# Self-attention of a fused perceiver layer: scores between the two halves of the value products, one PSUM bank per token tile, two copies moved from VectorE to ScalarE

## The chip, the cores and the metric

The kernel runs on one core of one Trainium2 chip. The metric is device time in microseconds (us), the median of several executions; lower is better. The engines named below are TensorE (PE in the profile; its weight loads are PEld), VectorE (DVE), ScalarE (ACT), GpSimd (POOL) and SyncE (SP, which issues transfers). PSUM has 8 banks of 512 float32 per partition; the kernel calls it `PS`.

## The reference

The reference is a chain of six residual blocks on x of shape (8, 64, 256). The change is in the fifth, a self-attention with 16 heads of 16 columns over 64 tokens in each of 8 batches:

```
# x = x + _L1_attn_ref(_layernorm(x), W_qkv, W_proj, b_proj, ln_gamma, ln_beta, centers)
qkv = einsum('bnd,ed->bne', x, W_qkv).reshape(B, N, 3, H, hd).transpose(2, 0, 3, 1, 4)
q, k, v = qkv[0], qkv[1], qkv[2]
attn = einsum('bhnd,bhmd->bhnm', q, k) * hd ** -0.5
attn = softmax(attn, axis=-1)            # N = 64 < P + 1, so no spatial bias is added
out = einsum('bhnm,bhmd->bhnd', attn, v).transpose(0, 2, 1, 3).reshape(B, N, D)
out = einsum('bnd,ed->bne', out, W_proj) + b_proj
return out + layernorm(x) * ln_gamma + ln_beta
```

Before it come a cross-attention with bias, a linear attention, a dense feed-forward of 8 experts and a second cross-attention; behind it comes a routed feed-forward of 8 experts. Everything is float32.

## The kernel before

Each engine has its own hand-written program; nothing is scheduled automatically. The order on an engine is the order of the code, and engines meet at semaphores: `then_inc` on an instruction counts up when it ends, `wait_ge` holds an engine's queue. The 512 tokens are 4 tiles t of 128 (two batches each). The self-attention runs in these steps.

PE: the projections of queries and keys, `L1088`, go to banks 4 to 7 (`e_qk`). Then all value products, `L1095`: batches 0 to 3 into bank 0 and 4 to 7 into bank 1 (`e_v` counts the two halves). Then `scores(0)` to `scores(3)`, `L1108`: tiles 0 and 1 share banks 4 to 7, tiles 2 and 3 share banks 0 to 3, which hold the values, so that scores(2) waits until these are copied out (`e_vsb`, four copies). `turned(t)`, `L1128`, transposes the probabilities of tile t into two banks of 4 to 7. `weighted(t)` multiplies them with ones (`L1140`, the softmax sums) and with the values (`L1146`); before the change tiles 2n and 2n+1 share bank 2n for values and bank 2n+1 for sums. The order is turned 0, 1, 2, weighted 0, 1, turned 3, weighted 2, 3. Last the projection, `L1167`, into banks 4 to 7 (`e_out` per tile).

ACT: copies queries and keys out (`L1492`, `L1494`, `L1497`), then the lower 64 partitions of both value banks into `vpair` (`L1502`), loads the table of Exp and then runs, in this order, Exp (`L1507`) of tiles 0 and 1, the two copies of turned tile 0 (`L1512`), Exp 2, copies 1, Exp 3, copies 2, and one of the two copies of tile 3 (`L1523`).

DVE: one key copy (`L1863`), the upper 64 partitions of both value banks (`L1868`), then for every tile a maximum (`L1876`) and a subtraction (`L1877`). Its wait for tile 0 is for two tiles of scores (`e_s` 2), for tile 2 for four. Then `output(0)`: reciprocal of the sums of two tiles (`L1884`) and product with the values (`L1885`); the second copy of turned tile 3 (`L1891`), `output(1)`. Then the residual norm, tile by tile: `L399`, `L383`, `L384`, `L388`, `L392`, while PE transposes each finished tile (`L414`) and fills the time between with products that nobody reads (`warm`, `L354`). POOL adds the norm's affine part to x beside all this. SP waits for all four `e_out` before it loads the router's weights and experts 6 and 7.

Of the kernel before, what the change touches and what calls it, by code (L numbers as in the profile page):

```python
# [11 lines left out]
P = 128  # L12
B, S, D = 8, 64, 256
TOK = B * S
NT = TOK // P
KC = D // P
KEYS = 1024
KT = KEYS // P
H, DK = 16, 16
# [108 lines left out]
def perceiver(nc, A, out):  # L128
    sems = {}

    def sem(name):
        if name not in sems:
            sems[name] = nc.alloc_semaphore(name)
        return sems[name]
# [12 lines left out]
    xnT = sb("xnT", KC, TOK)  # L147
# [13 lines left out]
    PS = nc.alloc_psum_tensor("PS", [P, 8, 512], F32)  # L161

    def C(name):
        a, b = CONST_AT[name]
        return consts[:, a:b]
# [27 lines left out]
    def bank(n, k=1):  # L193
        return PS[:, n:n + k, :].rearrange("p a b -> p (a b)")
# [4 lines left out]
    def settle(eng):  # L199
# [71 lines left out]
    PT = ce(NT, H // 2, P)  # L271
# [6 lines left out]
    vpair = [nc.alloc_sbuf_tensor_at(f"vpair{n}", [P, B // 2, H // 2, 2, DK], F32, offset=at)  # L278
             for n, at in enumerate((xnT_h_at, xnT_l_at))]
# [17 lines left out]
    base3, base, start3, start = cf(NT, NEXP), cf(NT), cf(NT, NEXP), cf(NT)  # L297
# [198 lines left out]
    with nc.Block() as block:  # L496
# [200 lines left out]
        def _(pe):  # L697
# [14 lines left out]
            for mo in range(KC):  # L712
                for ki in range(KC):
                    last = pe.matmul(bank(2 + mo), wq0[:, ki, mo * P:(mo + 1) * P], xnT[:, ki],
                                     start=ki == 0, stop=ki == KC - 1)
# [46 lines left out]
            def scores(b, i, q, half, first=False):  # L762

                pe.wait_ge(sem("a_kl"), b * 4 + 2 * q + half + 1)
                if q == 0 and half == 0:
                    pe.wait_ge(sem("a_qz"), b * 2 + 2)
                if not first:
                    pe.wait_ge(sem("a_z"), b * 16 + q * 8 + half * 4)
                c = slice(half * 512, (half + 1) * 512)
                for n, (part, k) in enumerate(((qz_h, kT_h), (qz_h, kT_l), (qz_l, kT_h))):  # L770
                    for j in range(4):
                        r = slice(32 * j, 32 * j + 32)
                        last = pe.matmul(bank(j), part[i][r, q].rearrange("p a b -> p (a b)"), k[r, q, c],  # L773
                                         start=n == 0, stop=n == 2)
                        if n == 2:
                            last.then_inc(sem("a_s"), 1)
# [92 lines left out]
            for c in range(FC):  # L869
                if c >= 4:  # L870
                    pe.wait_ge(sem("a2_g"), c - 3)
                for ki in range(KC):
                    last = pe.matmul(bank(c % 4), w1_0[:, ki, c * P:(c + 1) * P], xnT[:, ki],
                                     start=ki == 0, stop=ki == KC - 1)
# [214 lines left out]
                                         start=ki == 0, stop=ki == KC - 1)  # L1089
                    last.then_inc(sem("e_qk"), 1)  # L1090
            wv_pairs = wqkv[:, :, 2 * D:3 * D].rearrange("p k (g h d) -> p k g h d", h=2, d=DK)
            for b in range(B):
                for ki in range(KC):
                    for h2 in range(2):
                        last = pe.matmul(PS[64 * h2:64 * h2 + 64, b // 4, (b % 4) * P:(b % 4 + 1) * P],  # L1095
                                         xnT[:, ki, b * S:(b + 1) * S], wv_pairs[:, ki, :, h2, :],
                                         start=ki == 0, stop=ki == KC - 1)
                if b % 4 == 3:
                    last.then_inc(sem("e_v"), 1)

            def scores(t):

# [6 lines left out]
                                             qTe[r, kc, tk], kz[r, kc, :, tk], start=True, stop=True)  # L1109
                last.then_inc(sem("e_s"), 1)  # L1110

            pe.wait_ge(sem("e_qsb"), 2)
            pe.wait_ge(sem("e_ksb"), 2)
            scores(0)
            scores(1)
            pe.wait_ge(sem("e_vsb"), 4)
            scores(2)
            scores(3)
# [14 lines left out]
            def weighted(t):  # L1133

                def at(kc):
                    return kc * D + (t % 2) * P

                for kc in range(KC):
                    for j in range(4):
                        pe.matmul(PS[32 * j:32 * j + 32, 2 * (t // 2) + 1, at(kc):at(kc) + P], C("pair32"),  # L1140
                                  PT[:, t, 2 * j + kc, :], start=True, stop=True)
                for kc in range(KC):
                    for b2 in range(2):
                        b = 2 * t + b2
                        for j in range(4):
                            last = pe.matmul(PS[32 * j:32 * j + 32, 2 * (t // 2), at(kc) + b2 * S:at(kc) + (b2 + 1) * S],  # L1146
                                             vpair[b // 4][:, b % 4, 4 * kc + j, :, :].rearrange("p h d -> p (h d)"),
                                             PT[:, t, 2 * j + kc, b2 * S:(b2 + 1) * S], start=True, stop=True)
                last.then_inc(sem("e_o"), 1)
# [5 lines left out]
            for t in range(NT):  # L1155
                if t == 2:
                    turned(3)
                if t < 3:
                    pe.wait_ge(sem("e_te"), 2 * t + 2)
                else:  # L1160
                    pe.wait_ge(sem("e_te3"), 2)
                weighted(t)
            for t in range(NT):
                if t % 2 == 0:
                    pe.wait_ge(sem("e_a"), t // 2 + 1)
                for k in range(KC):
                    last = pe.matmul(PS[:, 4 + t, 0:D], aT[:, k, t * P:(t + 1) * P],  # L1167
                                     wproj[:, k], start=k == 0, stop=k == KC - 1)
                last.then_inc(sem("e_out"), 1)
# [102 lines left out]
        def _(act):  # L1272
# [224 lines left out]
                last = act.activation(kz[:, 1, h2, :], bank(7), ACT.Copy, scale=half2[:, h2:h2 + 1])  # L1497
            last.then_inc(sem("e_ksb"), 1)
            act.wait_ge(sem("e_set"), 2)
            for n in range(2):  # L1500
                act.wait_ge(sem("e_v"), n + 1)
                act.copy(vpair[n][0:S, :, :, 0, :],  # L1502
                         PS[0:S, n, :].rearrange("p (b g d) -> p b g d", b=4, d=DK)).then_inc(sem("e_vsb"), 1)
            def exps(t):
                act.wait_ge(sem("e_z"), t + 1)
                z = Ze[:, t].rearrange("p a b -> p (a b)")
# [12 lines left out]
            turned(1)  # L1519
            exps(3)  # L1520
            turned(2)
            act.wait_ge(sem("e_t"), 7)
            act.copy(PT[:, 3, 0:4, :].rearrange("p a b -> p (a b)"), bank(6)).then_inc(sem("e_te3"), 1)  # L1523
            for t in range(NT):
                tile_std(act, 9, t)
            turned_act(act, 9, xnT, 0)
# [28 lines left out]
        def _(dve):  # L1555
# [307 lines left out]
            dve.tensor_tensor(kz[:, 0], bcast(bank(5), 1, (2, TOK)), bcast(C("half2"), 2, (2, TOK)),  # L1863
                              ALU.mult).then_inc(sem("e_ksb"), 1)
            dve.wait_ge(sem("e_set"), 2)
            for n in range(2):
                dve.wait_ge(sem("e_v"), n + 1)
                dve.tensor_copy(vpair[n][S:P, :, :, 1, :],  # L1868
                                PS[S:P, n, :].rearrange("p (b g d) -> p b g d", b=4, d=DK)).then_inc(sem("e_vsb"), 1)

            def scores(t):
                s4 = PS[:, 4 * (1 - t // 2):4 * (1 - t // 2) + 4, (t % 2) * D:(t % 2 + 1) * D]\
# [4 lines left out]
                dve.tensor_tensor(Ze[:, t].rearrange("p (j c) k -> p j c k", j=4), s4, bcast(m4, 3, (4, 4, S)),  # L1877
                                  ALU.subtract).then_inc(sem("e_z"), 1)

            def output(n):  # L1880
                tk = slice(n * D, (n + 1) * D)
                dve.wait_ge(sem("e_o"), 2 * n + 2)
                num, total = (PS[:, 2 * n + i, :].rearrange("p (k c) -> p k c", k=KC) for i in range(2))
                ch.step(dve.reciprocal(rie[:, :, tk], total))  # L1884
                dve.tensor_tensor(aT[:, :, tk], num, rie[:, :, tk], ALU.mult).then_inc(sem("e_a"), 1)  # L1885

            for t in range(NT):
                scores(t)
            output(0)
            dve.wait_ge(sem("e_t"), 8)  # L1890
            dve.tensor_copy(PT[:, 3, 4:8, :].rearrange("p a b -> p (a b)"), bank(7)).then_inc(sem("e_te3"), 1)  # L1891
            output(1)
            dve.wait_ge(sem("e_yown"), 8)
            residual_norm(dve, ch, 9, sem("e_out"), (4, 5, 6, 7), x_tok, x_tok, xn_tok)
            ch.sync()
# [134 lines left out]
```

## Time and profile before

| | before |
|---|---|
| three runs, us | 892.08, 889.93, 894.46 (median 892.08) |
| the profiled execution's own time, us | 891.09 |
| its span from first to last instruction, us | 889.3 |
| PE busy / DVE busy / ACT busy, share of the span | 94% / 58% / 47% |
| mean granted TensorE clock | 0.988 |
| chain that ended last | PE 83%, DVE 9%, DMA 3%, ACT 2%, issue 2% |

The profile lists busy times per engine, then groups of instructions by line, with what ended the idle time in front of them. The chain that ended last is read from the end backwards: at each step it names what released the next. In the timeline a row is a start, a duration, an engine, a line, the operation with output and input, and in brackets how long the engine was idle before it and what released it. Matmuls in float32 are recorded as two (transposes as one). PEclk is the TensorE clock that was granted, 1.00 for 2.4 GHz and 0.50 for 1.2 GHz. The self-attention lies between about 753.7 us (first `L1088`) and 796 us (the last transposed tile behind it) of the span.

### The profile page before, as it was taken

How to read it: one execution, taken by the hardware profiler on the slowest of the kernel's cores; microseconds unless marked ns; L12 is line 12 of the kernel's file. 1: busy time of each engine (PE TensorE's matmuls, PEld its weight loads, DVE VectorE, ACT ScalarE, POOL GpSimd, SP SyncE). 2: the span in 40 equal slices, each digit the busy share in tenths (PEclk: the TensorE clock that was granted, in tenths of full speed). 3: DMA queues.
4: the chain of work that ended last, by engine and by line, in shares of the span. 5: the costliest groups of instructions: out<-in, count | busy, mean ns of one | idle time of the engine just before them, and what ended most of it. 6: DMA issues, size and time to landing. Idle time of an engine off the chain costs nothing.

```text
span 889.3 us, 20146 instructions
## 1 busy us (share of the span) xinstructions
PE 838.4 (94%) x7924; PEld 680.0 (76%) x7924; DVE 517.6 (58%) x1218; ACT 421.5 (47%) x853; POOL 103.8 (12%) x102
## 2 busy tenths in 40 slices
PE   7999999999889798999999999999989999879997
PEld 5888888888647796888888888885379957668785
DVE  6777887877537657555555555554356533675332
ACT  4666657667641224445455444443456542522221
POOL 1323331240000610000000000000011000400100
PEclk9999999999999899999999999999999999899999
DMA  8445664475180000303303303007326668033950
GB/s 319 173 144 197 232 217 168 161 261 179 48 355 1 3 4 0 140 3 141 143 0 141 141 8 134 0 0 248 130 93 240 247 252 341 13 131 117 377 235 25
DMA packets 26012, 128.15 MB, mean 144 GB/s; under 512 B 2376, under 2 KB 8416, under 8 KB 21856
## 3 DMA queue, kind: packets, MB, share of 16 engines
q1 hardware_dynamic: 24624, 110.87, 33.4%
q0 software_dynamic: 1328, 16.41, 4.7%
q8 instruction: 46, 0.75, 0.3%
q14 instruction: 14, 0.11, 0.0%
HBM read 126.75 MB, written 0.52 MB: 143 GB/s over the span
## 4 chain that ended last, share of the span: by engine, by line
PE 83%; DVE 9%; DMA 3%; ACT 2%; issue 2%; SPq 1%; DVEq 0%; ACTq 0%
PE PS L460 13%; PE PS L462 13%; PE PS L461 13%; PE PS L784 6%; PE PS L1229 3%; PE PS L905 3%; PE PS L796 3%; PE PS L773 3%; PE PS L1030 3%; PE PS L1241 3%; PE PS L1049 3%; PE PS L480 2%; PE PS L1018 2%; PE PS L1003 2%; DMA arena<-in_bias 2%
## 5 line engine op out<-in xcount | busy, mean ns | idle before, releaser
L1411 ACT CAST w_h<-arena 128x768 fp32r<-128x768 f32 x64 | 53.4, 835 | 124.8 <-PE PS L462 124.8
L1768 DVE TENSOR_TENSOR w_l<-arena,w_h 128x768 fp32r<-128x768 f32 x64 | 61.2, 957 | 86.7 <-ACT w_h L1411 86.6
L460 PE MATMUL PS<-xnT_h,w_h 128*128 128x512 f32 x256 | 99.7, 389 | 1.4 <-DVE xnT_l L454 1.4
L461 PE MATMUL PS<-xnT_l,w_h 128*128 128x512 f32 x256 | 99.6, 389 | 0.0
L462 PE MATMUL PS<-xnT_h,w_l 128*128 128x512 f32 x256 | 99.6, 389 | 0.0
L1613 DVE CUSTOM_DVE_ANT_0 arena<-PS,arena 128x512 f32<-128x512 f32 x128 | 86.8, 715 | 19.2 <-PE PS L773 18.0
L1309 ACT ACTIVATE arena<-arena 128x1024 f32<-128x1024 f32 x64 | 73.5, 1150 | 10.2 <-DVE arena L1613 10.1
L784 PE MATMUL PS<-consts,arena 128*128 128x128 f32 x512 | 68.3, 277 | 0.7 <-ACT arena L1314 0.4
L784 PEld LDWEIGHTS PS<-consts,arena 128*128 128x128 f32 x512 | 55.9, 141 | 10.6 <-issue 3.6
L1775 DVE TENSOR_TENSOR arena<-PS,arena 128x512 f32<-128x512 f32 x64 | 44.3, 692 | 29.4 <-PE PS L462 27.7
L460 PEld LDWEIGHTS PS<-xnT_h,w_h 128*128 128x128 f32 x256 | 48.0, 188 | 11.8 <-DVE xnT_l L454 1.8
L461 PEld LDWEIGHTS PS<-xnT_l,w_h 128*128 128x128 f32 x256 | 48.1, 188 | 9.9
L462 PEld LDWEIGHTS PS<-xnT_h,w_l 128*128 128x128 f32 x256 | 48.0, 188 | 9.9
L1620 DVE COPY arena<-PS 128x512 f32<-128x512 f32 x64 | 44.0, 688 | 16.9 <-PE PS L784 15.0
L460 PE MATMUL PS<-h_h,w_h 128*128 128x512 f32 x128 | 49.8, 389 | 0.0
L461 PE MATMUL PS<-h_l,w_h 128*128 128x512 f32 x128 | 49.8, 389 | 0.0
L462 PE MATMUL PS<-h_h,w_l 128*128 128x512 f32 x128 | 49.8, 389 | 0.0
L1314 ACT COPY arena<-PS 128x512 f32<-128x512 f32 x64 | 37.2, 584 | 24.8 <-PE PS L784 24.8
L661 POOL COPY tmp_tok<-arena 128x1024 f32 (+1 forms) x4 | 4.2, 1041 | 354.0 <-ACT arena L1451 334.0
L1780 DVE TENSOR_TENSOR h_l<-arena,h_h 128x512 fp32r<-128x512 f32 x64 | 43.8, 684 | 1.4 <-ACT h_h L1421 1.4
L1421 ACT CAST h_h<-arena 128x512 fp32r<-128x512 f32 x64 | 39.5, 617 | 4.8 <-DVE arena L1775 4.8
L1416 ACT ACTIVATE arena<-PS 128x512 f32<-128x512 f32 x64 | 38.3, 598 | 3.3 <-PE PS L462 3.1
(316 smaller groups left out, 1783.9 us busy)
## 6 DMA issues: line engine op xcount, KB each, us to landing
arena<-in_bias SPq DMA_DIRECT2D x64, 512.0 KB, 4.3
arena<-in_wall SPq DMA_DIRECT2D x8, 3072.0 KB, 10.0
arena<-in_wf SPq DMA_DIRECT2D x8, 2052.0 KB, 11.6
hT<-in_ctxT SPq DMA_DIRECT2D x12, 1024.0 KB, 6.0
arena<-in_ctxT SPq DMA_DIRECT2D x4, 1024.0 KB, 7.0
arena<-in_ctxG SPq DMA_DIRECT2D x4, 1024.0 KB, 5.1
hT<-in_ctxG SPq DMA_DIRECT2D x4, 1024.0 KB, 4.9
arena<-in_w SPq DMA_DIRECT2D x2, 1024.0 KB, 6.1
```

The costliest lines, as they stand in the source:

```text
L460: pe.matmul(out, a[0], b[0], start=start, stop=False)
L461: pe.matmul(out, a[0], b[1], start=False, stop=False)
L462: return pe.matmul(out, a[1], b[0], start=False, stop=stop)
L784: last = pe.transpose(PS[:, n, c * P:(c + 1) * P], ring[:, u, (4 * g + c) * P:(4 * g + c + 1) * P], C("ident"))
L1309: act.activation(ring[:, u, :], ring[:, u, :], ACT.Exp, bias=nmax0[:, 1, u:u + 1], scale=-1.0, accum_out=rsum0[:, u:u + 1]).then_inc(sem(" ...
L1411: act.copy(w_h[:, s % 4, :], stage[s // 8 % 2][:, s % 8, :]).then_inc(sem("c_wh"), 1)
L1421: act.copy(h_h[:, s % 4, :], hm[:, s % 2, :]).then_inc(sem("c_hh"), 1)
L1613: dve.tensor_tensor_reduce(out=ring[:, u, c], in0=bank(j), in1=ring[:, u, c], scale=-1.0, scalar=nmax0[:, 0, u:u + 1] if half else 3e38, o ...
L1620: dve.tensor_copy(pT[:, u % 4, 0:4, :].rearrange("p a b -> p (a b)"), bank(tile_bank("T", u, 0)))\
L1768: dve.tensor_tensor(w_l[:, s % 4, :], stage[s // 8 % 2][:, s % 8, :], wide(w_h[:, s % 4, :]), ALU.subtract).then_inc(sem("c_wl"), 1)
L1775: dve.tensor_tensor(hm[:, s % 2, :], bank(2 + s % 2), sg[:, s % 2, :], ALU.mult)\
L1780: dve.tensor_tensor(h_l[:, s % 4, :], hm[:, s % 2, :], wide(h_h[:, s % 4, :]), ALU.subtract)\
```

## The change

PE computes the first half of the value products, then scores 0 and 1, then the second half, then scores 2 and 3. ACT now takes three of the four value copies (both halves of bank 1) and both copies of turned tile 3; DVE keeps one value copy and loses the other and the copy `L1891`. Sums and values of a tile go into one bank, bank t, and `output` runs per tile, four times, each on half the columns; the projection waits tile by tile.

```
+            def values(n):
+                for b in range(4 * n, 4 * n + 4):
+                    ...
+                last.then_inc(sem("e_v"), 1)
...
+            values(0)
             pe.wait_ge(sem("e_qsb"), 2)
             pe.wait_ge(sem("e_ksb"), 2)
             scores(0)
             scores(1)
+            values(1)
             pe.wait_ge(sem("e_vsb"), 4)
             scores(2)
             scores(3)
...
                 def at(kc):
-                    return kc * D + (t % 2) * P
+                    return kc * P
...
-                        pe.matmul(PS[32 * j:32 * j + 32, 2 * (t // 2) + 1, at(kc):at(kc) + P], C("pair32"),
+                        pe.matmul(PS[32 * j:32 * j + 32, t, D + at(kc):D + at(kc) + P], C("pair32"),
...
-                if t < 3:
-                    pe.wait_ge(sem("e_te"), 2 * t + 2)
-                else:
-                    pe.wait_ge(sem("e_te3"), 2)
+                pe.wait_ge(sem("e_te"), 2 * t + 2)
                 weighted(t)
             for t in range(NT):
-                if t % 2 == 0:
-                    pe.wait_ge(sem("e_a"), t // 2 + 1)
+                pe.wait_ge(sem("e_a"), t + 1)
...
# ACT
+            values(0, 0)
+            values(1, 0)
+            values(1, 1)
...
             turned(2)
-            act.wait_ge(sem("e_t"), 7)
-            act.copy(PT[:, 3, 0:4, :].rearrange("p a b -> p (a b)"), bank(6)).then_inc(sem("e_te3"), 1)
+            turned(3)
...
# DVE
-            def output(n):
-                tk = slice(n * D, (n + 1) * D)
-                dve.wait_ge(sem("e_o"), 2 * n + 2)
-                num, total = (PS[:, 2 * n + i, :].rearrange("p (k c) -> p k c", k=KC) for i in range(2))
+            def output(t):
+                tk = slice(t * P, (t + 1) * P)
+                dve.wait_ge(sem("e_o"), t + 1)
+                num, total = (PS[:, t, i * D:(i + 1) * D].rearrange("p (k c) -> p k c", k=KC) for i in range(2))
                 ch.step(dve.reciprocal(rie[:, :, tk], total))
                 dve.tensor_tensor(aT[:, :, tk], num, rie[:, :, tk], ALU.mult).then_inc(sem("e_a"), 1)
...
-            output(0)
-            dve.wait_ge(sem("e_t"), 8)
-            dve.tensor_copy(PT[:, 3, 4:8, :].rearrange("p a b -> p (a b)"), bank(7)).then_inc(sem("e_te3"), 1)
-            output(1)
+            for t in range(NT):
+                output(t)
```

On PE, from the projections of queries and keys to the last scores, the changed kernel's `L1097` are the value products and `L1109` the scores, before `L1095` and `L1108`:

```order
 L1088 MATMUL PS<-xnT,arena 128x512 x7
-L1095 MATMUL PS<-arena,xnT 64x128 x32
-L1108 MATMUL PS<-arena 64x128 [waits e_ksb,e_qsb]
-L1108 MATMUL PS<-arena 64x128 x31
-L1108 MATMUL PS<-arena 64x128 [waits e_vsb]
-L1108 MATMUL PS<-arena 64x128 x31
```

```order
+L1097 MATMUL PS<-arena,xnT 64x128 x16
+L1109 MATMUL PS<-arena 64x128 [waits e_ksb,e_qsb]
+L1109 MATMUL PS<-arena 64x128 x31
+L1097 MATMUL PS<-arena,xnT 64x128 x16
+L1109 MATMUL PS<-arena 64x128 [waits e_vsb]
+L1109 MATMUL PS<-arena 64x128 x31
```

The first 32 scores stand in front of 16 of the 32 value products, and the wait for the value copies stands behind these.

On DVE, from the last maximum to the first step of the residual norm, before:

```order
L1876 TENSOR_REDUCE arena<-PS 128x16 [waits e_s]
L1877 TENSOR_TENSOR hT<-PS,arena 128x1024 [waits dve_own]
L1884 RECIPROCAL tmp_tok<-PS 128x2x256 [waits e_o]
L1885 TENSOR_TENSOR aT<-PS,tmp_tok 128x2x256 [waits dve_own]
L1891 COPY arena<-PS 128x512 [waits e_t]
L1884 RECIPROCAL tmp_tok<-PS 128x2x256 [waits e_o]
L1885 TENSOR_TENSOR aT<-PS,tmp_tok 128x2x256 [waits dve_own]
L399 TENSOR_TENSOR x_tok<-PS,x_tok 128x256 [waits e_out,e_yown]
```

and of the changed kernel:

```order
L1887 RECIPROCAL tmp_tok<-PS 128x2x128 [waits e_o]
L1888 TENSOR_TENSOR aT<-PS,tmp_tok 128x2x128 [waits dve_own]
L1887 RECIPROCAL tmp_tok<-PS 128x2x128 [waits e_o]
L1888 TENSOR_TENSOR aT<-PS,tmp_tok 128x2x128 [waits dve_own]
L1887 RECIPROCAL tmp_tok<-PS 128x2x128 [waits e_o]
L1888 TENSOR_TENSOR aT<-PS,tmp_tok 128x2x128 [waits dve_own]
L1887 RECIPROCAL tmp_tok<-PS 128x2x128 [waits e_o]
L1888 TENSOR_TENSOR aT<-PS,tmp_tok 128x2x128 [waits dve_own]
```

Two pairs on 512 columns became four pairs on 256, and nothing stands between them.

## Rows read from the trace of the kernel before

**Rows 1.** Chain that ended last, 760 to 789: start us, us, what.
```profile
760.84 3.65 PE PS L1095 x64
764.49 1.15 PE PS L1108 x64
...
765.66 1.24 DVE arena L1876
...
777.41 0.44 PE PS L1140 x16
777.85 0.50 PE PS L1146 x32
...
784.88 3.37 DVE tmp_tok L1884
...
788.87 0.42 DVE x_tok L399
```
**Rows 2.** Timeline, 760 to 771, of ACT and PE around value copies and Exp.
```profile
760.88 1.27 ACT L1497 ACTIVATE arena<-PS,consts 128x512 f32<-128x512 f32 x2 [1.12 <-PE PS L1088]
...
762.84 0.58 ACT L1502 COPY vpair<-PS 64x512 f32<-64x512 f32 x1 [0.69 <-PE PS L1095]
...
765.13 1.28 ACT L1507 ACT_TABLE_LOAD   x1
...
768.18 1.06 ACT L1507 ACTIVATE hT<-hT 128x1024 f32<-128x1024 f32 x1 [1.76 <-DVE hT L1877]
...
770.68 5.54 PE L1128 MATMUL PS<-consts,hT 128*128 128x128 f32 x24 [4.17 <-DVE hT L1877]
```
**Rows 3.** Timeline, 774 to 784, of DVE and PE around the outputs.
```profile
774.08 1.22 DVE L1877 TENSOR_TENSOR hT<-PS,arena 128x1024 f32<-128x1024 f32 x1
774.09 1.06 ACT L1512 COPY arena<-PS 128x512 f32<-128x512 f32 x2
...
778.22 1.09 PE L1128 MATMUL PS<-consts,hT 128*128 128x128 f32 x8
778.37 3.36 DVE L1884 RECIPROCAL tmp_tok<-PS 128x512 f32<-128x512 f32 x1 [3.06 <-PE PS L1146]
...
782.37 0.68 DVE L1891 COPY arena<-PS 128x512 f32<-128x512 f32 x1
783.10 0.87 PE L1140 MATMUL PS<-arena,consts 128*32 128x128 f32 x16 [2.77 <-DVE arena L1891]
783.73 1.09 PE L1146 MATMUL PS<-arena,vpair 128*32 128x64 f32 x32
```
**Rows 4.** Groups by line and shape on DVE: xcount | busy us, mean ns.
```profile
L1884 DVE RECIPROCAL tmp_tok<-PS 128x512 f32<-128x512 f32 x2 | 6.7, 3356 | 4.9 <-PE PS L1146 4.9
...
L1728 DVE RECIPROCAL arena<-arena 128x16 f32<-128x16 f32 x1 | 0.3, 253 | 0.0
```
**Rows 5.** Stretches: us, busy of PE, PEld, DVE, ACT, POOL (records), PEclk.
```profile
766.50:769.50 3.00, 0.01 (x1) 0.00 (x0) 2.93 (x4) 1.06 (x1) 1.42 (x2) 1.00 0.02 5
770.00:776.50 6.50, 5.82 (x32) 5.18 (x36) 5.24 (x5) 5.31 (x8) 0.00 (x0) 0.50 0.00 0
...
780.50:783.00 2.50, 0.00 (x0) 0.00 (x0) 2.47 (x3) 0.30 (x1) 0.00 (x0) 1.00 0.00 0
783.50:786.50 3.00, 3.00 (x48) 2.56 (x38) 1.62 (x1) 0.00 (x0) 0.00 (x0) 0.50 0.03 5
```
**Rows 6.** A stretch in the linear attention, same columns as rows 5.
```profile
295.20:298.50 3.30, 1.25 (x32) 1.00 (x29) 3.23 (x8) 0.93 (x3) 2.42 (x5) 1.00 0.01 2
```
**Rows 7.** Timeline of PE in the residual norm, 789 to 797.
```profile
789.01 1.99 PE L1167 MATMUL PS<-arena,aT 128*128 128x256 f32 x8 [1.27 <-DVE aT L1885]
791.50 0.44 PE L414 MATMUL PS<-consts,xn_tok 128*128 128x128 f32 x2 [0.50 <-DVE xn_tok L392]
791.78 1.03 PE L354 MATMUL PS<-consts 128*128 128x256 f32 x4
793.01 0.44 PE L414 MATMUL PS<-consts,xn_tok 128*128 128x128 f32 x2 [0.20 <-DVE xn_tok L392]
```

More of the change, by code:

```diff
@@ L1091, in _ @@
             wv_pairs = wqkv[:, :, 2 * D:3 * D].rearrange("p k (g h d) -> p k g h d", h=2, d=DK)
[L1092 to L1099, printed above, removed]
+            def values(n):
+                for b in range(4 * n, 4 * n + 4):
+                    for ki in range(KC):
+                        for h2 in range(2):
+                            last = pe.matmul(PS[64 * h2:64 * h2 + 64, n, (b % 4) * P:(b % 4 + 1) * P],
+                                             xnT[:, ki, b * S:(b + 1) * S], wv_pairs[:, ki, :, h2, :],
+                                             start=ki == 0, stop=ki == KC - 1)
+                last.then_inc(sem("e_v"), 1)
             def scores(t):
@@ L1145, in weighted @@
                         for j in range(4):
-                            last = pe.matmul(PS[32 * j:32 * j + 32, 2 * (t // 2), at(kc) + b2 * S:at(kc) + (b2 + 1) * S],
+                            last = pe.matmul(PS[32 * j:32 * j + 32, t, at(kc) + b2 * S:at(kc) + (b2 + 1) * S],
                                              vpair[b // 4][:, b % 4, 4 * kc + j, :, :].rearrange("p h d -> p (h d)"),
@@ L1499, in _, with values @@
             act.wait_ge(sem("e_set"), 2)
-            for n in range(2):
+            def values(n, h2):
                 act.wait_ge(sem("e_v"), n + 1)
-                act.copy(vpair[n][0:S, :, :, 0, :],
-                         PS[0:S, n, :].rearrange("p (b g d) -> p b g d", b=4, d=DK)).then_inc(sem("e_vsb"), 1)
+                r = slice(S * h2, S * h2 + S)
+                act.copy(vpair[n][r, :, :, h2, :],
+                         PS[r, n, :].rearrange("p (b g d) -> p b g d", b=4, d=DK)).then_inc(sem("e_vsb"), 1)
+            values(0, 0)
+            values(1, 0)
+            values(1, 1)
             def exps(t):
@@ L1865, in _ @@
             dve.wait_ge(sem("e_set"), 2)
[L1866 to L1869, printed above, removed]
+            dve.wait_ge(sem("e_v"), 1)
+            dve.tensor_copy(vpair[0][S:P, :, :, 1, :],
+                            PS[S:P, 0, :].rearrange("p (b g d) -> p b g d", b=4, d=DK)).then_inc(sem("e_vsb"), 1)
             def scores(t):
```

## The prediction

> **What bounds the kernel now.** The page's table of busy times says PE, 94% of the span; that is an average over stages and does not hold in this one. I went to the chain that ended last and then, between 760 and 789 us, to the timeline. In that stretch the chain leaves PE [rows 1]: the value products, half of the scores, and from 765.66 the maximum and subtraction of four tiles on DVE; a detour over PE for transposes and weighted sums; and from 778.37 DVE again up to the residual norm, which starts at 788.87 (L399). From there DVE runs back to back, so what moves that start moves the end, and the routed feed-forward behind 796 us is a chain on PE that waits for the norm and moves with it. So I count DVE from its first maximum at 765.66 to 788.87, 23.21 us, in five pieces:
> - four tiles of maximum and subtraction: 765.66 to 775.30 (774.08 + 1.22) [rows 1, 3], 9.64 us;
> - idle before the first reciprocal, 3.06 us [rows 3];
> - first pair, reciprocal 3.36 and product up to the next start: 778.37 to 782.37, 4.00 us;
> - the copy of turned tile 3 and the idle behind it: 782.37 to 784.88, 2.51 us [rows 1, 3];
> - second pair: 784.88 to 788.87, 3.99 us [rows 1].
>
> **Part 1: scores before the second half of the values.** The 64 records of value products take 3.65 us, the 64 of scores 0 and 1 take 1.15, and DVE starts when these end [rows 1]. The first half of the values is released to ACT at 762.84 [rows 2]. Scores 0 and 1 in its place end at about 762.82 + 1.15 = 763.97, and DVE starts at 764.0: 1.65 us earlier. Their other wait is for ACT's key copies, 760.88 + 1.27 = 762.15 [rows 2], 0.4 us before PE has issued the first half. DVE's one remaining value copy starts with ACT's at 762.84 and needs 0.7 us as before, done at 763.55. Both covers hold.
>
> Behind this, the second half of the values ends near 765.85; ACT copies it twice, 1.06 us as two copies in a row take [rows 3], until 766.93. There stands the new wait: ACT now takes both copies where DVE shared them, scores 2 and 3 are queued behind it on PE and the Exp table behind it on ACT. Scores 2 and 3 end near 768.25; DVE needs them at 764.0 + 4.8 = 768.8, slack 0.5. The table load of 1.28 us [rows 2] ends at 768.25, and Exp 0 starts 0.07 us later than before (768.18), though its input is ready at 766.5. So the 1.65 us of DVE do not reach ACT's first tile: Exp 1 follows at once, and PE turns tile 0 at 769.45 instead of 770.68 [rows 2]. That is no loss on the chain, since the wait that ends last behind is another one (part 2).
>
> **Part 2: idle before the first output, 3.06 us.** After it, weighted(0) alone must be done. It needs DVE's last subtraction (764.0 + 9.64 = 773.64) because banks 0 to 3 hold scores 2 and 3 until then, and tile 0's copies, near 771.4. Before, DVE waited for PE, which at half clock turned tile 2 until 776.22 (770.68 + 5.54 [rows 2]) and then did weighted 0 and 1. In the changed kernel the transposes 0 and 1 run from 769.45, and tile 2's follow Exp 2: with tile 2's input at 771.3, Exp 2 ends near 772.45 and the 8 transposes at full clock take 0.86 us (8 records in 1.09 with the last one's length [rows 3]), done near 773.45. Then weighted(0): 0.15 us of release, 0.44 + 0.50 us [rows 1], 0.2 for the last record's length: DVE starts at 774.9. Idle 1.25 us: gain 1.81.
>
> **Part 3: four outputs instead of two, and no copy.** The reciprocal takes 3356 ns for 512 columns and 253 for 16 [rows 4]: 6.26 ns a column, so 1.76 us for 256. The product takes 0.69 for 512 and a 256-column operation 0.42 (L399 [rows 1]). A pair to the next start is 1.76 + 0.02 + 0.35 = 2.13, four are 8.52, against 4.00 + 3.99: the split costs 0.53. The copy and the idle behind it, 2.51, go. Do the sums arrive in time? DVE wants tiles 1 to 3 at 777.0, 779.2 and 781.3. PE does weighted(1) until 775.9, turns tile 3 (Exp 3 ends near 774.75) until 776.7, ACT copies until 777.4, weighted(3) ends near 779. ACT's now fourth copy pair has 2 us of cover. Gain 1.98. The projection waits tile by tile and has DVE's pace; its last tile ends near 784.4, while DVE wants it four norm steps later. SP's loads behind `e_out` start about as much earlier; no row there is late.
>
> The row of DVE's copy (0.68 us at 782.37 [rows 3]) shows it between two outputs on the engine that sets the end, while ACT has idle time there. Against moving it speaks the Trainium skill, "TensorEngine Tiling (Array Packing)", Performance Considerations, which says that after a faster TensorE the copies out of PSUM can become the bottleneck and should be shared by ScalarE and VectorE. By that rule DVE would keep the copy and the gain would be 4.7; by the rows it is 5.4. The trace does not bear the rule out at this place.
>
> **Sum:** 1.65 + 1.81 + 1.98 = 5.4 us. DVE's start of L399 goes from 788.87 to 783.4. Small unknowns: PE changes the shape of its tiles twice more (0 to 0.2 us each, only the first on the chain and that one stood there before), sums and values share a bank (no row; from -0.2 to 0.3 a tile, at most one on the chain). I take 0 for both. With these the gain is 4.6 to 6.2.
>
> The profiled execution took 891.09 and the three runs have a median of 892.08; the mean of the four is 891.9. So 891.9 - 5.4 = 886.5 us (885.7 by the profiled execution, 886.7 by the median).
>
> **Rivals.** The granted clock decides two of them. In the trace of before it fell to 0.50 after PE had been idle from 766.5 to 770.7, and again after 780.3 to 783.1; it was still 0.50 at 776.5, after 5.8 us of work, and at 786.5, after 3.4 us, the second time [rows 2, 3, 5]. It also fell behind a stretch in which PE worked 1.25 of 3.30 us in bursts [rows 6], and did not fall in the projection and norm, with one gap of 1.27 us [rows 7].
> - *A, the clock falls early.* PE now works 1.2 us between two gaps of 1.2 each (765.85 to 769.45), near to the burst pattern. Then 24 transposes take 24 x 0.213 = 5.1 us, until 774.55, and weighted(0) 0.87 + 0.88 (783.10, 783.73 [rows 3]) instead of 0.94: DVE starts 1.4 us later, 776.3. If the clock stays down, tile 2's output is late by 0.9 more. Gain 4.0 to 3.1, 888. For it: the pattern. Against: no gap is as long as 3 us, and transposes without a pause would bring the clock back before tile 2 ends, and then almost nothing is lost.
> - *B, the clock falls late.* From 779 on PE works 0.9 us in each 2.13 and pauses 1.7 before the first transposed tile at 786.0. At half clock a tile of the norm takes 2 x (0.22 + 0.87) = 2.2 us on PE against DVE's 1.51 (791.50 to 793.01 [rows 7]), so PE falls behind by 0.7 a tile: 1.5 us if it recovers after two tiles, up to 3 with the router's first products. Gain 3.9 to 2.4, 888.
> - *C, slower: the reciprocal does not halve.* No row has one of 256 columns or with two rows of 128. If each of the four takes what the 512 took, each pair costs 1.6 more, 6.4 in all: gain 5.4 - 6.4 = -1.0, 892.9. It turns to a loss from 3.1 us each. Against: 16 columns take 0.25 us.
> - *D, it does not do what it says:* scores 0 and 1 are held by a key copy, or ACT's third copy delays scores 2 by over its slack of 0.5. Then part 1 is lost: gain 3.8, 888.1.
>
> **Chances.** Forecast (gain 4.6 to 6.2) 0.60, A 0.13, B 0.18, C 0.03, D 0.06. The range takes in A and most of B and about 1 us of scatter on either side (the runs of before lie 2.5 below and above their middle): 884.6 to 889.9. A measurement of this kernel can tell 0.5%, 4.5 us, from no change. The forecast lies above that by little, so about 0.5 of its 0.6 counts as faster, and a fifth of A, B and D: faster 0.57, within 0.5% 0.40, slower 0.03.
>
> **What would show it.** In the changed profile: the first maximum on DVE starts 3.2 us after the first value product (before 4.9); Exp 0 follows the table load without idle; the idle before the first reciprocal is 1.25 us; four reciprocals of 1.76 with no idle between; PEclk 1.00 in the transposes. Wrong it would be by a PEclk of 0.50 behind the scores or in the norm, by reciprocals over 2 us, or by idle on DVE before the second to fourth output, which would mean that ACT's copies decide.

## The result and the profile after

| | before | changed |
|---|---|---|
| median of 20 runs each, us | 893.18 (888.70 to 897.79) | 888.59 (886.20 to 891.98) |
| ratio of the times | | 0.9955, 95% interval 0.9940 to 0.9969 |
| profiled execution, span, us | 889.3 | 890.2 |
| DVE's first maximum, after the first query projection | 11.95 | 10.20 |
| first reciprocal | 24.66 | 21.40 |
| first step of the residual norm (`L399`) | 35.16 | 29.91 |
| the router's first product | 42.71 | 38.29 |

By the ratio of the times the kernel became faster by 0.45%, 4.0 us (2.8 to 5.4 by the interval); the two medians lie 4.6 us apart. It was forecast at 886.5 us, 5.4 us less than 891.9, with a range of 884.6 to 889.9.

The profiled execution of the changed kernel has a longer span than that of before, though the stage is shorter. The first query projection (`L1088`) began at 753.71 us before and at 758.46 here, and in the twelve profiles of the experiments below, whose code up to that point is the same as before's, anywhere from 752.9 to 759.5. That scatter lies ahead of the change and is larger than its gain. So I read the stage from the first `L1088` on, which is the zero of the lower four rows (us); every "at" in the text below counts from there too, unless it names the span. After the router's first product the kernels take the same time within 0.6 us.

The chain that ended last, of the changed kernel, 765 to 797 us of the span (start us, us, what); it answers to [rows 1]:

```profile
765.59 1.90 PE PS L1097 x32
767.49 1.13 PE PS L1109 x63
768.62 1.92 PE PS L1097 x32
...
770.57 0.58 ACT vpair L1502
...
771.17 0.58 ACT vpair L1502
...
771.77 1.28 ACT L1512
...
773.06 1.07 ACT hT L1512
...
774.17 4.60 PE PS L1131 x24
778.77 0.57 PE PS L1143 x16
779.35 0.49 PE PS L1149 x32
...
779.86 1.77 DVE tmp_tok L1887
...
788.37 0.42 DVE x_tok L399
...
790.53 0.42 DVE xn_tok L392
...
791.00 0.44 PE PS L414 x2
791.43 1.62 PE PS L354 x4
793.06 0.43 PE PS L414 x2
793.49 1.58 PE PS L354 x4
```

Between the scores and the first output the chain no longer runs over DVE. It runs over the second half of the values, ACT's two copies, the Exp table, Exp 0 and PE's transposes, and returns to DVE at 779.86. That is so in this execution, in which the transposes ran in part at half clock; where they ran at full clock the chain does run over DVE (e10 below). At the end it leaves DVE once more: from 791.00 PE sets the pace, with 1.6 us for four records of `L354`.

The timeline of DVE in the changed kernel around the outputs (start, us, operation; in brackets the idle before it and its releaser), against [rows 3]:

```profile
777.09 1.23 DVE L1880 TENSOR_TENSOR hT<-PS,arena 128x1024 f32<-128x1024 f32 x1
...
779.86 1.76 DVE L1887 RECIPROCAL tmp_tok<-PS 128x256 f32<-128x256 f32 x1 [1.55 <-PE PS L1149]
...
781.66 0.42 DVE L1888 TENSOR_TENSOR aT<-PS,tmp_tok 128x256 f32<-128x256 f32 x1
...
782.00 1.75 DVE L1887 RECIPROCAL tmp_tok<-PS 128x256 f32<-128x256 f32 x1
...
784.12 1.75 DVE L1887 RECIPROCAL tmp_tok<-PS 128x256 f32<-128x256 f32 x1
```

The four outputs follow each other every 2.12 us with no idle between. The idle of 3.06 us before the first one has become 1.55, and the copy with its 1.83 us of idle is gone.

Stretches of the changed kernel (us, busy time of PE, PEld, DVE, ACT, POOL with records, PEclk), which answer to [rows 5]:

```profile
770.60:771.70 1.10, 0.00 (x0) 0.00 (x0) 1.10 (x2) 1.07 (x2) 1.02 (x2) 1.00 0.00 0
773.10:774.10 1.00, 0.00 (x0) 0.00 (x0) 1.00 (x2) 1.00 (x2) 0.00 (x0) 1.00 0.00 0
774.50:777.50 3.00, 3.00 (x16) 2.84 (x14) 2.93 (x4) 2.58 (x4) 0.00 (x0) 0.50 0.00 0
778.00:784.00 6.00, 6.00 (x210) 5.46 (x208) 4.38 (x5) 4.85 (x8) 0.00 (x0) 1.00 0.01 3
...
791.50:794.50 3.00, 3.00 (x9) 2.30 (x8) 2.76 (x11) 0.59 (x2) 0.00 (x0) 0.50 0.95 306
795.00:798.00 3.00, 3.00 (x22) 2.50 (x21) 0.29 (x1) 2.07 (x4) 0.00 (x0) 1.00 1.00 427
```

The clock fell twice to its lower level (1.2 GHz), at 774.3 and at 791.4: behind two pauses of 1.3 and 1.2 us around scores 2 and 3, and in the norm behind pauses of PE of 0.85, 0.99 and 1.36 us. Both are the places of the rivals A and B. From `L399` to the router's first product it took 8.38 us, before 7.55.

### The profile page after: what moved, and what is told of

Same layout as the page of the kernel before. It is cut to its first block, busy times and chain, and to the rows that moved or that the text cites. A ratio compares the mean times of both kernels' runs of the same rounds, so it can differ in the third digit from the quotient of the medians.

```text
span 890.2 us, 20150 instructions
## 1 busy us (share of the span) xinstructions
PE 840.5 (94%) x7924; PEld 681.8 (77%) x7924; DVE 517.6 (58%) x1220; ACT 422.3 (47%) x855; POOL 103.7 (12%) x102
## 4 chain that ended last, share of the span: by engine, by line
PE 81%; DVE 8%; DMA 4%; ACT 3%; issue 3%; SPq 1%; DVEq 0%; ACTq 0%
PE PS L460 13%; PE PS L462 13%; PE PS L461 13%; PE PS L784 5%; PE PS L1030 4%; PE PS L1228 3%; PE PS L1049 3%; PE PS L905 3%; PE PS L1240 3%; PE PS L796 3%; DMA arena<-in_bias 3%; PE PS L773 3%; PE PS L480 2%; PE PS L1018 2%; PE PS L1003 2%
```

## The experiments

Two questions are open after the result: whether the three parts of the change are worth what the sum said, and what the two falls of the clock cost. All marks in us, each row from one profiled execution of that kernel ("split" is the split of the value products, "pairs" are outputs for two tiles at once):

| kernel | first maximum | first reciprocal | L399 | router | L399 to router | ratio of times (95%) |
|---|---|---|---|---|---|---|
| before | 11.95 | 24.66 | 35.16 | 42.71 | 7.55 | 1 |
| changed | 10.20 | 21.40 | 29.91 | 38.29 | 8.38 | 0.9955 (0.9940 to 0.9969) |
| e1, split alone | 10.21 | 21.96 | 32.52 | 40.06 | 7.54 | 0.9981 (0.9959 to 1.0003) |
| e2, no split | 11.95 | 22.82 | 31.32 | 39.48 | 8.16 | 0.9971 (0.9945 to 0.9997) |
| e3, pairs | 10.21 | 21.96 | 29.95 | 37.62 | 7.67 | 0.9957 (0.9932 to 0.9982) |
| e4, copy on DVE | 10.21 | 21.08 | 30.18 | 37.73 | 7.55 | 0.9965 (0.9946 to 0.9984) |
| e5, filled | 10.21 | 21.40 | 29.91 | 37.45 | 7.54 | 0.9930 (0.9899 to 0.9962) |
| e6, early Exp | 10.20 | 21.07 | 29.57 | 37.13 | 7.56 | 0.9966 (0.9930 to 1.0003) |
| e7, both | 10.20 | 21.07 | 29.58 | 37.13 | 7.55 | 0.9950 (0.9916 to 0.9984) |
| e8, changed | 10.21 | 21.50 | 30.01 | 38.39 | 8.38 | 0.9955 (0.9917 to 0.9993) |
| e9, filled | 10.21 | 21.08 | 29.58 | 37.13 | 7.55 | 0.9944 (0.9908 to 0.9979) |
| e10, changed | 10.20 | 21.07 | 29.57 | 37.12 | 7.55 | 0.9949 (0.9927 to 0.9971) |
| e11, changed | 10.21 | 21.50 | 30.01 | 38.24 | 8.23 | one execution |
| e12, before filled | 11.95 | 24.40 | 34.29 | 42.13 | 7.84 | 0.9978 (0.9953 to 1.0004) |

Where the clock is the same, a mark repeats within 0.02 us from profile to profile (first maximum, e9 and e10 throughout). That is far finer than the times, whose intervals are 2.6 to 6.8 us wide, so the verdicts rest on the marks. Since each mark is of a single execution, a difference between two of them holds the clock of both.

**e1: the split alone.**

```
+            values(0)
             pe.wait_ge(sem("e_qsb"), 2)
             pe.wait_ge(sem("e_ksb"), 2)
             scores(0)
             scores(1)
+            values(1)
...
# ACT
+            values(0, 0)
+            values(1, 0)
+            values(1, 1)
...
# DVE
-            for n in range(2):
-                dve.wait_ge(sem("e_v"), n + 1)
...
+            dve.wait_ge(sem("e_v"), 1)
```

(made on the kernel before; outputs in pairs and DVE's copy of tile 3 stay)

> Only the first part of the change is made: scores 0 and 1 between the halves of the value products, ACT takes three of the four value copies. Outputs in pairs and one copy of turned tile 3 on DVE, as before. Measured from the first query projection (L1088) to the first step of the residual norm (L399), before took 35.16 us and the changed kernel 29.91. My theory: the split is worth 1.3 to 1.7 us at DVE's first output by itself, and 2.4 if the clock comes back before the transposes end as it did in the changed kernel; 32.1 to 33.9 us. Rival (the split is worth nothing, since Exp 0 does not start earlier behind ACT's third copy and the table load): 35.2 within 0.3.

`L399` came at 32.52, 2.64 earlier than before and within what I had expected. The rival (no gain, because Exp 0 does not start earlier) falls. It is more than DVE's 1.74 us: the first reciprocal waits for two weighted tiles, and PE's transposes ran at full clock in this execution. DVE's rows of e1, timeline:

```profile
775.60 3.36 DVE L1892 RECIPROCAL tmp_tok<-PS 128x512 f32<-128x512 f32 x1 [2.10 <-PE PS L1149]
...
779.60 0.68 DVE L1899 COPY arena<-PS 128x512 f32<-128x512 f32 x1
782.16 3.36 DVE L1892 RECIPROCAL tmp_tok<-PS 128x512 f32<-128x512 f32 x1 [1.88 <-PE PS L1149]
```

The idle of 1.88 us behind the copy is all there: the split does nothing for it. As before the change, the clock fell at the end of PE's pause there (at 780.5 of the span).

**e2: the change without the split.**

```
             values(0)
+            values(1)
             pe.wait_ge(sem("e_qsb"), 2)
             pe.wait_ge(sem("e_ksb"), 2)
             scores(0)
             scores(1)
-            values(1)
             pe.wait_ge(sem("e_vsb"), 4)
```

(and two value copies on each of ACT and DVE)

> The changed kernel without its first part: all value products in front of the scores, two value copies each on ACT and DVE; outputs per tile and ACT's copies of tile 3 as in the change. My theory: DVE's first maximum is 1.65 us later than in the changed kernel, PE turns tile 0 at half clock as before, the first output starts some 2.3 us later, L1088 to L399 is 32.3 us (29.91 in the changed kernel, 35.16 before). Rival (split worth nothing): 29.9 to 30.3.

31.32. The direction is my theory's, the size is not: I had expected 32.3 with transposes at half clock until their end, as before. Here the clock came back before tile 2's transposes, and the idle before the first reciprocal was 1.21 us, as with the split. PE's transposes of e2, timeline:

```profile
770.32 3.35 PE L1131 MATMUL PS<-consts,hT 128*128 128x128 f32 x16 [4.17 <-DVE hT L1880]
...
773.89 1.09 PE L1131 MATMUL PS<-consts,hT 128*128 128x128 f32 x8 [0.22 <-ACT hT L1511]
```

So the split's own worth, both with tile 2 turned at full clock, is 22.82 - 21.08 = 1.74 us at the first reciprocal (against e4, e9, e10): DVE's 11.95 - 10.21.

Nothing in e2's edit brings the clock back sooner. Up to the transposes, which begin at 16.97 in all three, PE, ACT and DVE do the same at the same distances in before, e12 and e2, yet PEclk was 0.50 for 6.9 us in the first two and for 3.5 us in e2. So before's mark holds a loss to the clock that before need not have: with e2's clock its first reciprocal would stand at about 23.7 (an estimate: 22.82, and 0.89 that pairs wait longer, e3 less e10), not at 24.66. About 1.0 us of every gain against before's row is this (0.7 against e12). It also explains the sum of the parts: alone, e1 and e2 gain 2.64 and 3.84 at `L399`, together 6.48, while the change gains 5.59 at full clock; the same 1.0 us is counted in both.

**e3: outputs in pairs.**

```
-                dve.wait_ge(sem("e_o"), t + 1)
+                dve.wait_ge(sem("e_o"), 2 * n + 2)
...
-            for t in range(NT):
-                output(t)
+            for n in range(2):
+                output(n)
```

(with the banks and the projection's waits of before)

> The changed kernel with outputs in pairs of tiles again (two reciprocals of 512 columns, banks as before), all else as changed. My theory: DVE waits for two weighted tiles, 0.9 us more, and saves the 0.5 us that splitting costs: 30.3 us from L1088 to L399, 0.4 over the changed kernel's 29.91; no measurable difference in time. Rival (one bank per tile and early first output are the main gain of the change): 31.5 or more.

29.95 against 29.57 of the changed kernel at the same clock (e10): 0.38 us for outputs per tile with one bank each, as the sum had it (0.9 more idle, 0.5 less for splitting). My figure of 30.3 had been set on the first profile's 29.91, in which the transposes ran at half clock. DVE's timeline of e3:

```profile
775.84 3.36 DVE L1888 RECIPROCAL tmp_tok<-PS 128x512 f32<-128x512 f32 x1 [2.10 <-PE PS L1149]
...
779.84 3.35 DVE L1888 RECIPROCAL tmp_tok<-PS 128x512 f32<-128x512 f32 x1
```

With the copy on ACT the second pair follows with no idle even in this form: against e1, which differs in the copy alone, `L399` comes 2.57 us earlier. That does not yet make the layout the small part; e4 has the other half of that comparison.

**e4: the second copy of tile 3 on DVE again.**

```
             for t in range(NT):
                 output(t)
+                if t == 0:
+                    dve.wait_ge(sem("e_t"), 8)
+                    dve.tensor_copy(PT[:, 3, 4:8, :].rearrange("p a b -> p (a b)"), bank(7)).then_inc(sem("e_te3"), 1)
```

> The changed kernel with the second copy of turned tile 3 on DVE again, between the first and the second output. My theory: the copy adds its 0.6 us to DVE's chain and nothing comes back, 30.5 us from L1088 to L399. By the Trainium skill, TensorEngine Tiling (Array Packing), Performance Considerations (share the copies out of PSUM between ScalarE and VectorE) it would be 29.9 or less.

30.18, with the transposes at full clock, against 29.57 at the same clock: 0.61 us, the start-to-start time of that copy. (The expected 30.5 was set on 29.91, as in e3.) The timeline of DVE in e4:

```profile
777.45 0.68 DVE L1900 COPY arena<-PS 128x512 f32<-128x512 f32 x1
778.05 1.75 DVE L1891 RECIPROCAL tmp_tok<-PS 128x256 f32<-128x256 f32 x1
```

Nothing comes back for it. The page's rule (the Trainium skill, "TensorEngine Tiling (Array Packing)", Performance Considerations) does not hold at this place, where one of the two engines is the chain and the other waits.

There is no idle behind the copy, though it stands in DVE's queue. e1, e3, e4 and e10 are the four combinations of two edits, all with the split and with the transposes at full clock; `L399` comes at:

| | copy on DVE | copy on ACT |
|---|---|---|
| outputs in pairs | 32.52 (e1) | 29.95 (e3) |
| outputs per tile | 30.18 (e4) | 29.57 (e10) |

Either edit alone takes away the wait behind the copy. In pairs the second output needs the last weighted tile, whose products wait for the copy; per tile two more outputs lie between the copy and the one that needs it. Part of that wait is the clock, which fell behind PE's pause in e1 and in none of the other three at that place; e12 below prices such a fall at 0.62 us. So the copy's move is worth 2.57 us in pairs and 0.61 per tile, and the outputs per tile are worth 2.34 us with the copy on DVE and 0.38 with it on ACT. Which of the two is "the small part" depends on which is undone first; together they are worth 2.95.

**e5: PE's pauses between the projection tiles filled.**

```
             for t in range(NT):
+                if t >= 2:
+                    for _ in range(2):
+                        pe.matmul(PS[:, 4 + t, D:2 * D], C("ident"), consts[:, 0:D], start=True, stop=True)
                 pe.wait_ge(sem("e_a"), t + 1)
...
+            warm(pe, 2, 2)
```

> The changed kernel with six more products that nobody reads on PE (256 columns each, 0.43 us a pair of records at full clock), two each in front of projection tiles 2 and 3 and two behind tile 3, so that PE does not pause while DVE makes the outputs. In the changed kernel's profile PEclk fell to 0.50 at 791.5, after pauses of 0.85, 0.99 and 1.36 us on PE, and the way from L399 to the router's first product took 8.38 us instead of 7.55. My theory (the clock costs what the norm lost): PEclk stays 1.00 there and that way takes 7.6 us. Rival (the norm is longer for another reason, the earlier start of the router's and experts' transfers): 8.3 us with PEclk at 1.00. Time 0 to 1 us below the changed kernel's.

The way from `L399` to the router took 7.54 us with PEclk at 1.00 throughout. The transfers started as early as in the changed kernel, so that rival falls. One profile, though, could have been luck; in it the clock fell behind the scores as in the changed kernel's first.

**e6: the Exp table early.**

```
             values(0, 0)
+            act.activation(small[:, 192:193], small[:, 64:65], ACT.Exp)
             values(1, 0)
```

> The changed kernel with one Exp of a single column on ACT behind its first value copy, so that the table load of 1.28 us lies in ACT's idle time. My theory: Exp 0 starts 1.3 us earlier, PE pauses less before the transposes and the clock stays up, but the first output is bound by DVE's last subtraction: idle before the first reciprocal 1.25 us instead of 1.55, gain 0.3 us. Rival (ACT's third copy and the table load decide the first output): the first reciprocal starts about 1.3 us earlier.

ACT's timeline in e6 shows the table loaded ahead of the two copies, and Exp 0 right behind them:

```profile
765.74 1.28 ACT L1506 ACT_TABLE_LOAD   x1
767.03 0.20 ACT L1506 ACTIVATE small<-small 128x1 f32<-128x1 f32 x1
768.12 1.18 ACT L1502 COPY vpair<-PS 64x512 f32<-64x512 f32 x2 [0.89 <-PE PS L1097]
769.33 1.06 ACT L1513 ACTIVATE hT<-hT 128x1024 f32<-128x1024 f32 x1
771.12 1.06 ACT L1513 ACTIVATE hT<-hT 128x1024 f32<-128x1024 f32 x1 [0.74 <-DVE hT L1881]
```

Exp 0 began 1.3 us earlier, and Exp 1 then waited for DVE. The first reciprocal came at 21.07, and at 21.07 and 21.08 in e10 and e9 without the early table. So ACT's third copy and the table load cost the first output nothing at full clock. Whether the early table keeps the clock up isn't shown: the transposes ran at full clock in e6 and e7, and also in five of nine profiles without it.

**e7: both.** The edits of e5 and e6 together.

> The changed kernel with both additions, the six products in the tail and the early Exp table. My theory: the two gains add, L1088 to the router's first product 37.2 us (38.29 in the changed kernel, 42.71 before), 5.5 us under before in all. Rival: one of them takes away the other's ground, 38 us.

37.13, as expected, but e6 with the early table alone, e9 with the products alone and e10 with neither reach 37.13, 37.13 and 37.12 too, where the clock did not fall or fell at a harmless place. The changed kernel reaches by itself, in one of its four profiles, what the two additions reach together.

**e8, e10 and e11: the changed kernel again; e9: the filled one again.** No edit to the kernels named.

> The changed kernel as it is, on the same chip as the three variants, for a second profile. If the granted clock falls by chance of the moment, the stretches behind the scores and in the norm need not both fall here; L1088 to L399 is 29.6 us with full clock in the transposes and 29.9 without, L399 to the router's first product 7.6 or 8.4. Time 0.3 to 0.6% under before.

> The changed kernel with the six products in PE's pauses between the projection tiles once more. If these pauses are what lets the clock fall in the norm, PEclk stays 1.00 from 20 us behind the first query projection on, and L399 to the router's first product is 7.55 us again; whether the transposes run at half clock depends on the moment and may differ. If the first look was luck, it falls here as in two looks at the changed kernel, 8.4 us.

> The changed kernel once more, beside the filled one on the same chip. The clock falls somewhere between the outputs and the norm; 8.4 us from L399 to the router's first product if it falls in the norm, 7.6 if during the outputs. Time 0.3 to 1 us over the filled version.

> A third look at the changed kernel's clock. If the place of the fall is a matter of the moment, the transposes behind the scores run at full clock in some looks: first reciprocal at 21.08 us behind the first query projection with it, 21.4 to 21.5 without.

Behind the scores, nine profiles (changed, e1, e3, e4, e5, e8, e9, e10, e11) have PE do the same at the same distances up to the transposes. The clock fell there in four (changed, e5, e8, e11) and did not in five. The first reciprocal came at 21.40 to 21.50 or at 21.08 in those with output per tile. So A's price is 0.3 to 0.4 us, and whether it is paid is a matter of the moment. With the transposes at full clock the chain between the scores and the first output is DVE's, as the prediction had it; the chain that ended last, of e10:

```profile
777.80 1.24 DVE hT L1880
...
779.08 0.65 PE PS L1143 x16
779.73 0.49 PE PS L1149 x32
...
780.24 1.77 DVE tmp_tok L1887
```

In the tail, the changed kernel's four profiles all had a fall in the norm. Three took 8.38, 8.38 and 8.23 us from `L399` to the router; the fourth (e10) took 7.55, as before, so that its fall cost nothing. I had expected that only of a fall during the outputs, but e10's stands in the norm too, just at its start. Stretches of e10, both in its norm, and of e9, from the outputs to the router:

```profile
789.30:792.50 3.20, 2.69 (x8) 1.71 (x7) 2.96 (x12) 0.72 (x3) 0.00 (x0) 0.51 0.06 5
793.00:796.50 3.50, 3.36 (x19) 2.41 (x18) 2.01 (x8) 1.71 (x5) 0.00 (x0) 1.00 0.86 333
```

```profile
784.00:789.00 5.00, 4.87 (x23) 3.78 (x22) 4.90 (x7) 0.02 (x1) 0.00 (x0) 1.00 0.01 3
789.00:796.00 7.00, 6.09 (x30) 4.39 (x30) 5.49 (x21) 2.13 (x7) 0.00 (x0) 1.00 0.60 209
```

(e10 starts its `L1088` at 759.17 and e9 at 759.13, so the two spans compare directly; `L399` of e10 starts at 788.74.) What a fall in the tail costs goes by how far behind `L399` it begins: 0.2 us behind in e4 and e10 it cost nothing, 0.5 us behind in e3 0.1 us, 1.6 in e12 0.3, and 2.2 to 3.0 in e2, e11, e8 and the first profile 0.6 to 0.8. The late ones have PE at half clock while it turns the norm's tiles one after the other; the early ones are over soon after the first tile, and PE makes it up.

With the six products none of three profiles (e5, e7, e9) had a fall in the tail, and all took 7.54 or 7.55. That these products keep the clock up is borne out by no more than that: e6 had no fall without them, and e7 shares e6's early table, so that like against like it is two profiles (e5, e9) against four. In the times it can't be told: 0.9930 and 0.9944 filled, 0.9955 and 0.9949 as changed beside them on the same chips, with intervals that overlap, and e10 came 0.3 us under the filled e9 (890.56, 890.89), where I had expected 0.3 to 1 us over.

**e12: the kernel before with its own pause filled.**

```
                 else:
+                    warm(pe, 4, 5)
                     pe.wait_ge(sem("e_te3"), 2)
                 weighted(t)
```

> The kernel before with five products that nobody reads on PE in its pause of 2.8 us ahead of the last weighted tile (before its wait for the copies of turned tile 3), where PEclk fell to 0.50 at 783.4. My theory: the pause was part of the cost of DVE's copy there, weighted(3) then takes 1.0 us instead of 1.75, the second reciprocal starts 0.8 us earlier (30.4 instead of 31.17 behind the first query projection), and L399 follows at 34.4 instead of 35.16. Rival: nothing changes, since the fillers hold weighted(3) up.

`L399` came at 34.29, 0.87 us earlier than before. PE and DVE of e12 around the second reciprocal, timeline:

```profile
785.84 2.43 PE L354 MATMUL PS<-consts 128*128 128x256 f32 x10
...
788.66 0.38 PEld L1140 LDWEIGHTS PS<-arena,consts 128*32 128x32 f32 x16 [0.81 <-DVE arena L1892]
...
789.82 3.36 DVE L1885 RECIPROCAL tmp_tok<-PS 128x512 f32<-128x512 f32 x1 [1.21 <-PE PS L1146]
```

The idle before that reciprocal is 1.21 us against 1.83: 0.62 us from the clock, while the other 0.26 us stood there already at the first reciprocal (24.40 against 24.66, a clock that came back sooner). But in this execution the clock fell later, in the norm, and took back 0.29 (7.84 against 7.55). The time of 0.9978 can't be told from no change.

## Why the prediction was right, and where not

The time lies in the range. The parts on DVE came out as forecast; what was wrong is the clock, on both sides of the comparison.

- **The bound.** DVE's chain from the first maximum to `L399` was the right thing to count. `L399` came 5.25 us earlier in the first profile and 5.59 at full clock, against 5.4 forecast. Not all of that is the change's: see "Before's own clock" below.
- **Part 1, 1.65 us.** DVE's first maximum came 1.75 us earlier (11.95 to 10.20), and e2 puts the worth at the first reciprocal at 1.74. The new wait behind ACT's third copy held scores 2 and 3 as said, with DVE not waiting for them.
- **Part 2, idle of 1.25 us.** With outputs per tile it was 1.21 us in all profiles with tile 2 turned at full clock and 1.54 to 1.64 in the four in which the clock fell behind the scores.
- **Part 3, 8.52 us for four outputs.** They took 8.51 (21.40 to 29.91). The reciprocal of 256 columns took 1.75 to 1.76 us, as the line through 512 and 16 columns gave; rival C falls. The copy and the idle behind it, 2.51 us in the sum, are 2.57 between e1 and e3; the split cost of 0.53 and the 0.9 of shorter wait are the 0.38 between e3 and e10.
- **What failed.** The step that failed is "PEclk 1.00" in the forecast with its 0.60, against only 0.13 and 0.18 for A and B. Behind the scores the clock fell in four of nine profiles, and in the norm in all four of the changed kernel, three times at a price, so that a fall somewhere is the rule and not the exception. By the prediction's own signs of being wrong, the first profile shows it. The prices of A and B were put too high instead: 1.4 us for A, measured 0.3 to 0.4, since the clock was back before the transposes ended (4.60 us for the 24, not 5.1) and weighted(0) ran at full clock (1.06 us, not 1.75); 1.5 us for B, measured 0.7 to 0.8, and nothing in e10. The two errors offset each other in part: more often and cheaper. The four profiles reach the router at 38.29, 38.39, 37.12 and 38.24, on average 4.7 us under before's one profile, and three of them, at 4.3 to 4.5 us, lie below the forecast gain of 4.6 to 6.2. The times say 4.0 (2.8 to 5.4).
- **Before's own clock.** The sum took from before's one trace that tile 2 is turned at half clock to its end. e2 shows that the same instructions can come out with half that stretch at 0.50, worth about 1.0 us at the first output. So up to 1.0 of the 1.81 us of part 2 is not shown to be the change's, and the marks, all read against that one trace, may flatter it by as much. How often before runs so is not shown: its two profiles (before and e12) both had 6.9 us at half clock.
- **The level.** The base of 891.9 came from four executions; twenty have a median of 893.2. That moved the predicted time, not the gain.
- **The bound of 0.5%.** I gave 0.57 to "faster by over 0.5%"; 0.45% was measured, with an interval that holds 0.5%. The loss to the clock, about 1.1 us at the router in three of four profiles, and before's 1.0 us are together of the size of what lies between them; the times are too coarse to show that it is they.

## What to carry to other kernels

Where two engines meet in a chain, ask which one's queue the work stands in, and count the start-to-start time of each instruction on that engine. A copy of 0.68 us in the wrong queue cost 2.57 us where the next output waited for products that waited for the copy, and 0.61 us, its own time, where other outputs lay between. Two edits that remove the same wait must be undone in all four combinations: undone one at a time, the outputs per tile looked worth 0.4 us and the copy's move 0.6, while together they are worth 2.95. When gains on a small stage are under the scatter of the whole, read marks inside the stage, counted from a point that the change doesn't touch, and read the granted clock beside each mark, in the kernel before as well.

## What the runs showed of the hardware

- The granted TensorE clock fell behind pauses far shorter than the 3 us seen before the change. With pauses of 1.3 and 1.2 us around 1.2 us of work it fell in four of nine profiles. In the tail, with 0.85, 0.99 and 1.36 us between 1.1 us of work each, it fell in all four profiles of the changed kernel, in e10 already behind the first two of these pauses. Identical instructions at identical distances gave both outcomes, and low stretches of 6.9 us (before, e12) and 3.5 us (e2); what decides the moment is not shown.
- The reciprocal on VectorE is linear in its columns: 253 ns for 16, 1.75 us for 256, 3.36 us for 512, about 6.3 ns a column, while a product of the same 256 columns takes 0.42 us.
- The Exp table load took 1.28 us and began as soon as ACT was free, ahead of the wait of the Exp behind it. In e6 an Exp of one column (0.20 us) placed it in ACT's idle time.
